# A decoder layer on one core: the B and x projections ahead of C, a new order of the expert stage, and block rows fetched from ScalarE's queue

### What is the reference?

```python
x = _layernorm(x + _L0_attn_ref(x, ...))     # state-space layer (scan) beside an MLP
x = _layernorm(x + _L0_xattn_ref(x, ctx_2048, ...))   # attention, 16 query heads, 4 key heads
x = _layernorm(x + _L0_ffn_ref(x, ...))      # experts
...
scores = _sigmoid(logits)                     # logits: 1024 tokens x 8 experts
topk_w, topk_i = jax.lax.top_k(scores, TOPK)  # TOPK = 2
topk_w = topk_w / jnp.sum(topk_w, axis=-1, keepdims=True)
gate = jax.nn.silu(jnp.einsum('th,eih->tei', xt, wg))
up = jnp.einsum('th,eih->tei', xt, wu)
expert_out = jnp.einsum('tei,ehi->teh', gate * up, wd)
out = jnp.einsum('te,teh->th', comb, expert_out)
sgate = jax.nn.silu(jnp.einsum('th,jih->tji', xt, sg))
sup = jnp.einsum('th,jih->tji', xt, su)
out = out + jnp.einsum('tji,jhi->th', sgate * sup, sd)   # two shared experts
```

### What does the change do?

- State-space layer: B/x is projected before C and copied out before C; at the change of a pair `b_dot_c` of the next pair comes after the output projection.
- Experts, weights: the rest of the tokens' rows and both halves of `split_down` leave POOL; ACT rounds the down weights (`round_dn`), DVE takes the rests. The first tile of a group waits for the gate half of its weights only, and for the up half later.
- Experts, router: `scores` and `choice` come before the groups on DVE; `ranks` comes after the second tile of group 0 and is 2 matmuls where it was 16, with a running sum over batches on DVE in its place; `places`, `owners` and `shares` come in the middle of group 0.
- Experts, order: `turn_block` before the third tile, `round_x`/`rest_x` right after the third tile's `gate`/`gated`, `round_h`/`rest_h` of a group's last tile before the next group's first `gate`/`gated`, the eviction behind `round_x`.
- Rows of block j+2 are fetched on ACT's queue right after `round_x(j)`; SP fetches blocks 0 and 1 alone.
- Tail: the mixes come ahead of the addition of shared expert 1 and stand within group 18; `down` of group 18 writes four banks; the norm is done in three pieces (`ROOTS`).

Cross attention is not touched. The diff, cut to its core:

```diff
@@ project_cbx
+                        pe.wait_ge(m_xs, j * 2)
+                        project(j, bx[:, :], BX0, 2).then_inc(m_xp, 1)
                         pe.wait_ge(m_w, j * 2)
                         for q in range(2):
                             project(j, bc[:, q, :], C0 + 2 * q * P, 2).then_inc(m_cp, 1)
-                        pe.wait_ge(m_xs, j * 2)
-                        project(j, bx[:, :], BX0, 2).then_inc(m_xp, 1)
@@ step
                             project_cbx(j + 1)
-                            b_dot_c(j + 1, 0)
...
                         mm.then_inc(m_out, 1)
+                        if c and not last:
+                            b_dot_c(j + 1, 0)
@@ SP
                 for j in range(NBLK):
                     if j + 4 <= LASTW:
                         load(j + 4)
-                    if j + 2 < NBLK:
-                        rows(j + 2)
                     store(j)
@@ POOL
-                split_down(0)
...
-                for w in range(1, LASTW + 1):
-                    split_down(w)
@@ PE
-                    pe.matmul(bx[0][:, 0:BATCH * E], upper[:, :], flat, start=True, stop=False)
-                    for d in range(1, BATCH):
-                        pe.matmul(bx[0][:, d * E:BATCH * E], ones[:, :], flat[:, 0:(BATCH - d) * E], start=False,
-                                  stop=(d == BATCH - 1))
-                    for b in range(BATCH):
-                        mm = pe.matmul(bx[1][:, 0:E], ones[:, :], sel[:, b, :], start=(b == 0), stop=(b == BATCH - 1))
-                    mm.then_inc(r_pf, 1)
+                    pe.matmul(bx[0][:, 0:BATCH * E], upper[:, :], flat, start=True, stop=True)
+                    pe.matmul(bx[1][:, 0:BATCH * E], ones[:, :], flat, start=True, stop=True).then_inc(r_pf, 1)
...
                     if q:
                         down(q - 1)
-                    gate_up(q, 2)
+                    else:
+                        ranks()
                     if 2 <= q <= NBLK:
                         turn_block(q - 1)
+                    gate_up(q, 2)
@@ ACT
+                def round_dn(w):
...
+                    act.activation(dn_hi[c][:, :, :], dn_raw[c][:, :, :], ACT.Copy).then_inc(w_dh[c], 1)
+
                 def round_x(j):
...
+                    if j + 2 < NBLK:
+
+                        if j == 0:
+                            act.wait_ge(r_scat, 16 * 2 * BATCH)
+                        act.dma_start(x_blk[j % 2][:, :, :],
+                                      xs[(j + 2) * BLK:(j + 3) * BLK, :].rearrange("(s p) d -> p s d", p=P)
+                                      ).then_inc(f_xb[j % 2], 16)
@@ DVE, in a group
+                    elif w <= LASTW:
+                        rest_gu(w, 1)
+                        rest_dn(w)
                     if q in (1, 2):
                         add(q - 1)
+                    if last:
+                        for b in range(2, 6):
+                            mix(b)
+                        for b in range(4):
+                            add_last(b)
+                    gated(IT * q + 2)
+                    if 2 <= q <= NBLK:
+                        rest_x(q - 1)
```

More of the change, by code:

```diff
@@ L733, in copies @@
                         act.wait_ge(m_g, j * 2)
+                        act.wait_ge(m_xp, j + 1)
+                        act.wait_ge(m_yd, j * 2)
+                        act.activation(bx_t[:, :, :], two(bx[:, :]), ACT.Copy).then_inc(m_x, 1)
                         for q in range(2):
@@ L1579, in experts @@
     LASTW = NBLK + 1
+    ROOTS = ((0, 4), (4, 6), (6, 8))
     with ExitStack() as layer:
@@ L1599, in experts @@
         upper = sb("upper_e", [P, P])
+        counts = [sb(f"counts{i}", [P, 4 + BATCH, E]) for i in range(2)]
         ones = sb("ones_e", [P, P])
@@ L2031, in places @@
                     dve.wait_ge(r_pf, 1)
-                    step(dve.tensor_tensor(over[:, :, :], bx[1][:, 0:E, None].broadcast_to([P, E, 4]),
+                    dve.wait_ge(r_pad, 2)
+                    per_b = lambda t: t[:, 0:BATCH * E].rearrange("p (b e) -> p b e", e=E)
+                    step(dve.tensor_copy(counts[0][:, 4:, :], per_b(bx[1])))
+                    for n, d in enumerate((1, 2, 4)):
+                        of, to = counts[n % 2], counts[(n + 1) % 2]
+                        step(dve.tensor_tensor(to[:, 4:, :], of[:, 4:, :], of[:, 4 - d:4 + BATCH - d, :], ALU.add))
+                    run = counts[1]
+                    step(dve.tensor_tensor(over[:, :, :], run[:, 4 + BATCH - 1, :, None].broadcast_to([P, E, 4]),
                                            steps_[:, None, :].broadcast_to([P, E, 4]), ALU.is_gt))
@@ L2121, in _ @@
                         owners()
+                        rest_dn(0)
+                        shares()
+                    elif w <= LASTW:
+                        rest_gu(w, 1)
+                        rest_dn(w)
+                    if q in (1, 2):
+                        add(q - 1)
+                    if last:
+                        for b in range(2, 6):
[3 more added lines that the diff above has]
+                    gated(IT * q + 2)
+                    if 2 <= q <= NBLK:
+                        rest_x(q - 1)
+                    if last:
+                        for b in range(4):
+                            norm_stats(b)
+                    gated(IT * q + 3)
+                    rest_h(IT * q + 2)
+                    if last:
+                        mix(6)
+                        mix(7)
+                        norm(0)
+                    gated(IT * q + 4)
+                    rest_h(IT * q + 3)
                     if q == 1:
-                        shares()
-                        rest_gu(1, 0)
-                        rest_gu(1, 1)
                         rest_x(0)
                 rest_h(IT * NG_ - 1)
-                for b in range(4):
-                    mix(b)
-                for b in range(4):
-                    norm_stats(b)
-                norm(0)
-                add(NG_ - 1)
-                for b in range(4, BATCH):
-                    mix(b)
-                for b in range(4, BATCH):
-                    norm_stats(b)
-                norm(1)
+                for n in (1, 2):
+                    for b in range(*ROOTS[n]):
+                        add_last(b)
+                    for b in range(*ROOTS[n]):
+                        norm_stats(b)
+                for n in (1, 2):
+                    norm(n)
 def _host_arrays(inputs):
```

143 lines of the change are left out of this document (68 added, 75 removed).

### What does the profiler show before the change?

How to read it: one execution, slowest core, us unless ns; L and a number is a source line. 1 busy time by engine, 2 the same in 40 slices (tenths; PEclk the granted TensorE clock), 3 DMA queues, 4 the chain that set the end, 5 groups by cost and what they waited for, 6 DMA issues and landing times. The chain is left out here.

```text
span 869.0 us, 15070 instructions
## 1 busy us (share of the span) xinstructions
PE 734.1 (84%) x4958; PEld 651.7 (75%) x4958; DVE 565.8 (65%) x1145; ACT 434.9 (50%) x985; POOL 445.1 (51%) x549
## 2 busy tenths in 40 slices
PE   5998998467999999999999977957889888899963
PEld 4886666356888888888888856937889788888853
DVE  5874677536788878787878845515666666666326
ACT  4443333146777767777767734213545455454310
POOL 0002556467987778777778725351243342434421
PEclk9999999789999999999999997978999999999986
DMA  8006000140100000000000002354464655640211
GB/s 265 1 1 225 1 1 1 45 166 25 56 8 0 6 0 6 1 6 6 0 0 0 2 1 95 113 191 152 159 210 148 218 164 184 203 155 13 69 40 49
DMA packets 45938, 64.80 MB, mean 75 GB/s; under 512 B 4288, under 2 KB 34880, under 8 KB 45632
## 3 DMA queue, kind: packets, MB, share of 16 engines
q1 hardware_dynamic: 43472, 59.79, 20.8%
q0 software_dynamic: 1536, 4.20, 1.5%
q10 hardware_dynamic: 880, 0.17, 0.1%
HBM read 53.14 MB, written 11.01 MB: 74 GB/s over the span
## 5 line engine op out<-in xcount | busy, mean ns | idle before, releaser
L1883 ACT ACTIVATE sg<-bg 128x256 f32<-128x256 f32 (+1 forms) x95 | 40.6, 429 | 177.6 <-PE bg L63 158.9
L61 PE MATMUL bg<-xb_hi,gu_hi 128*128 128x256 f32 x300 | 89.1, 297 | 30.6 <-issue 24.9
L1959 DVE TENSOR_TENSOR hf<-sg,bg 128x256 f32<-128x256 f32 (+1 forms) x95 | 45.0, 474 | 107.6 <-ACT sg L1883 104.7
L1736 POOL TENSOR_SCALAR dn_hi<-dn_raw 128x1280 fp32r<-128x1280 f32 x17 | 39.2, 2303 | 139.6 <-PE bd L63 138.2
L1201 ACT ACTIVATE prob<-b_s,nb,rs 128x256 f32<-128x256 f32 x128 | 70.8, 560 | 37.5 <-DVE nb L1285 37.0
L62 PE MATMUL bg<-xb_lo,gu_hi 128*128 128x256 f32 x300 | 86.9, 290 | 0.0
L63 PE MATMUL bg<-xb_hi,gu_lo 128*128 128x256 f32 x300 | 86.7, 289 | 0.0
L1386 POOL TENSOR_SCALAR prob<-prob,rec 128x256 f32<-128x256 f32 x128 | 82.7, 664 | 6.3 <-DVE rec L1331 6.3
L61 PEld LDWEIGHTS bg<-xb_hi,gu_hi 128*128 128x128 f32 x300 | 59.5, 198 | 33.3 <-issue 27.3
L61 PE MATMUL bd<-dn_hi,eh_hi 128*128 128x256 f32 x230 | 66.9, 291 | 5.1 <-issue 4.9
L63 PE MATMUL bd<-dn_hi,eh_lo 128*128 128x256 f32 x230 | 66.0, 287 | 0.8 <-issue 0.7
(11 more groups left out here) (291 smaller groups left out, 2613.5 us busy)
## 6 DMA issues: line engine op xcount, KB each, us to landing
gu_raw<-in_gu SPq DMA_DIRECT2D x17, 1280.0 KB
dn_raw<-in_dn SPq DMA_DIRECT2D x17, 640.0 KB
rows_in<-zero SPq DMA_DIRECT2D x1, 3840.0 KB, 13.9
x_blk<-rows_in SPq DMA_DIRECT2D x15, 256.0 KB, 4.9
rows_out<-y_sb SPq DMA_DIRECT2D x30, 128.0 KB, 1.7
wq_raw<-in_wq SPq DMA_DIRECT2D x1, 2048.0 KB, 7.8
wkv_raw<-in_wkv SPq DMA_DIRECT2D x1, 2048.0 KB, 12.4
wo_raw<-in_wo SPq DMA_DIRECT2D x4, 512.0 KB, 3.9
```

Source lines behind the costliest of these rows:

```text
L61: pe.matmul(out, lh, rh, start=first, stop=False)
L1736: pool.tensor_scalar(dh, dr, 1.0, 0.0, ALU.mult, ALU.add).then_inc(w_dh[c], 1)
L1883: act.activation(sg[:, u % 3, 0:width(u)], gate_of(u), ACT.Silu).then_inc(f_sg, 1)
L1959: dve.tensor_tensor(hf[:, u % 3, 0:width(u)], sg[:, u % 3, 0:width(u)], up_of(u), ALU.mult).then_inc(f_h, 1)
```

### How fast was the old version?

| | us |
|---|---|
| runs | 876.58, 873.05, 876.68 |
| median | 876.58 |
| profiled execution | 870.72 |
| its span | 869.0 |
| granted clock, mean of the span | 0.954 |

### What happened to the run time?

Run time went down by 6.0%.

| | us |
|---|---|
| changed kernel, four runs | 821.85, 822.28, 821.23, 823.37 |
| median | 822.07 |
| kernel before, median of the runs beside them | 874.82 |
| ratio, 95% interval | 0.9403, 0.9365 to 0.9441 |
| profiled execution of the changed kernel, its span | 821.85, 820.1 |

The account below looks back on a forecast made before the run. The prediction took PE to set the pace, with each block waiting for DVE's `xb_lo` and DVE for POOL. Its terms, 2.6 + 11.4 + 29.6 + 9.4 = 53.0, from 870.7 gave 817.7, plus 2.3 for spread: 820.0 us, range 807 to 839.

Parts of the forecast that it names:

- State-space layer: State-space layer: PE's wait of 0.87 us for ACT's copy goes at each of three pair changes, 2.6 in all.
- Start of the experts: First tile to block 0: earlier scatter and row fetch bring block 0 to 580, a gain of 11.4 us, ends 0 and 15.9.
- Blocks: Blocks and end of group 2: if `xb_lo` comes in time, PE sets the pace; gain 29.6 us, between 22 and 32.
- 11.45: Blocks: PE's need per block in us, 11.03 as seen in group 16 plus 0.42 for four transposes.
- the rows' fetch on ACT's queue has two blocks' time to land: Blocks: the fetch of rows on ACT's queue has two blocks' time to land; no us of its own.
- Tail: Last `down` to the end: 14.7 us left of 22.4, so 7.7 go; with further waits 9.4 taken, ends 4 and 11.
- PE has further waits in group 18 ... they may go: Tail, group 18: PE's further waits, like the 2.90 us before its last `down`, may go.
- A: Start of the experts: the holds strike DVE in group 0, early gain about 1 us, time 830; chance 0.20.
- B: Blocks: the chain to `xb_lo` sets the blocks, period 12.2 us, cost 10, time 830; chance 0.13.
- C: Blocks: ACT is held by its own row fetches until the rows land, time 847 to 910 us; chance 0.04.
- E: Blocks: the block's wait has another cause, each block keeps its 2.0 us, time 846; chance 0.06.
- D: Tail: mixes and gather hinder each other, 3.5 us, or 7.5 if added in full, time 828; chance 0.12.

Follow-up runs that it names:

- before_ssm: The kernel before with the state-space part of the change alone; span 864.0 us.
- after_ranks_late: The changed kernel with the router's sums, places, owners and shares behind the fifth tile of group 0 again; span 825.3 us.
- after_dn_pool: The changed kernel with the down weights' split back on POOL, the new order and the rows on ACT's queue kept; span 817.6 us.
- before_dn_moved: The kernel before with only the down weights' split taken from POOL to ACT and DVE; span 852.2 us.
- after_mix_last: The changed kernel with mixes 6 and 7 and the first norm behind the last rest of the hidden units; span 822.3 us.
- after_one_gather: The changed kernel with 14 of the 16 gather transfers left out, all mixes reading the first batch's rows; span 810.5 us.
- after_rows_sp: The changed kernel with all rows fetched on SP's queue as before; span 862.6 us.

### Why was the prediction right, and where its steps were not?

The time lies 2.1 above the forecast, and much of that closeness is luck. In the order of the sum the terms gave 1.3 more, 1.8 less, 4.4 more and 6.0 less than forecast, cross attention took 2.0 more, and the 2.3 that was added for the spread wasn't needed: the changed kernel's median lies 0.2 above its profiled execution. What held is the mechanism of the blocks, which gave 34.0 of the 48.9.

**State-space layer: right.** 0.87 forecast at each of three changes; 1.32, 0.94 and 0.95 measured, 3.2 together. The layer ends 3.9 earlier for 2.6 (3.4 in `before_ssm`). The rest lies ahead of the first of these changes: the `bb` there comes 0.9 earlier (0.2 in `before_ssm`).

**Start of the experts: size nearly right, reason only in part.** 11.4 forecast, 9.6 measured (1.5 and 8.1). The scatter moved as worked out: it starts 15.2 after the first tile for 22.2, 7.0 less, where 8.2 less 1.1 were forecast. The fifth tile waits 3.96 for "about 4". That block 0 starts at 579.85 for 580 is in part chance, since the 580 was counted from the instants of the kernel before, without the 2.6 of the state-space layer. And "the scatter and the fetch of the first rows move by as much", which I took to set block 0, is not what bounds it in the changed kernel: the rows have landed 4.4 before PE turns them. (They land 2.8 after their issue, where 4.9 was taken.) In `after_ranks_late`, whose scatter starts within 2 us of that of before, the stage takes 52.3, so 5.5 of the 8.1 come without the earlier scatter. What gave them is that PE no longer waits for the long holds of the earlier trace rows; the longest idle times of DVE and ACT are 7.02 and 6.44 there, ACT's ends with the weights' landing, and DVE's shortly after. Which part of the change did it was not found: `after_dn_pool` still has idle times of 9.39 (ACT) and 5.07 (DVE) during the scatter, and PE doesn't wait for them.

**Blocks: right, a little more than forecast.** 34.0 for 29.6, above the upper end of 32. The term that was mis-sized is PE's need, "11.45": blocks start 11.23 apart, which is 2.9 over 13 blocks. The four transposes take 0.43, for the 0.42 that they were given, but the 11.03 of group 16 held short halts, and it takes 10.80 in the changed kernel. Group 2 gained 2.1 (17.6 to 15.5), not 0.7. The cause in the kernel before was read correctly, for 1.2 of the 2.0, and `before_dn_moved` shows it. Two things the prediction didn't see: the new place of `xb_lo` is enough without moving the split, and "the rows' fetch on ACT's queue has two blocks' time to land" was put down as a cover, when it is the condition of the whole term: with the fetch on SP's queue the same order is 9 us slower than before in the blocks.

**Tail: the step that was mis-sized.** 9.4 forecast, 3.4 measured, below the lower end of 4. From the last `down` on 14.7 were forecast and 15.8 measured. The failed step is "PE has further waits in group 18 ... they may go": they grew. The 2.90 before the last `down` became 4.51, because mixes 6 and 7 and the first norm now stand ahead of the last product; without them it is 2.91 (`after_mix_last`). PE's halts during the gather, which the forecast left out though they stand in the trace of before, come to 5.4 for 3.9. Other executions say the same. In the four kernels with the tail of before the halts come to 1.8 to 3.9 and the last `down` starts 44.9 to 48.8 after group 17; in the five with the changed tail they come to 4.1 to 6.5, and it starts 52.1 to 52.8 after. By the means of these nine the change of the tail is worth 1.1, not 3.4. What the halts cost in the changed kernel, and the clock with them, is at most the 8.1 of `after_one_gather`, in which the mixes need not wait for their rows either.

**The rivals.** A, holds in group 0: not seen (the longest idle times there, 4.01 of DVE and 4.10 of ACT, lie under PE's fifth tile, while PE is busy). B: `xb_lo` has 0.5 to spare, which is just enough. C: fetches cost ACT 0.40 at the most. E: the wait is gone. D, mixes against gather issues, is seen in two issues of 16; the mixes cost the same beside the gather as without it:

```profile
773.69 1.00 DVE L2090 SCALAR_TENSOR_TENSOR acc<-gu_raw,share,acc 128x256 f32<-128x256 f32 x2
...
773.56 0.95 POOL L1746 DMA_INDIRECT gu_raw<-rows_out,slot  x1 [0.30 <-issue]
...
771.95 1.31 POOL L1746 DMA_INDIRECT gu_raw<-rows_out,slot  x1 [0.30 <-issue]
```

Two mixes took 1.00 beside an issue of 0.95, and 3.74 for eight alone. Fourteen issues take 0.94 to 0.99; the one of 1.31 began within an `eh_lo`, and one of 1.20 within a mix, 0.6 us together. The Trainium skill, "SBUF — State Buffer", section "Who interferes with whom", would have VectorE instructions with two inputs in SBUF and GpSimd instructions that read SBUF take turns. That agrees here with `eh_lo` beside POOL's `dn_lo` (1.90 for 0.42 in `after_dn_pool`). Most gather issues beside a mix show none of it.

### What carries over to other kernels?

A stretched instruction costs nothing by itself: look for what stands behind it on its engine that another engine wants next, and move that ahead, before moving work to another engine. When a consumer is moved earlier, look at the whole list of the queue that feeds it; a fetch behind a store that waits for a later stage undoes the gain, and a second queue that is worth nothing in the old order can carry the new one. Undo the parts of a joint change one at a time: here one part was worth 17 us alone and less than 1 us beside the others.

### What was unexpected of the hardware?

- During a train of 16 indirect transfers on POOL, PE begins, 14 to 21 us after the first of them, to go in steps: a few matmuls (one to four in the changed kernel), then 0.2 to 1.8 us idle (2.9 once), with no semaphore to wait for; it goes on until the train ends, or up to 3 us longer. It shows in the gather of all ten kernels that have the unbroken train, before and changed, and in the scatter of the changed ones and of `before_ssm`, at shares of the DMA engines of 0.51, 0.37 and 0.22. In the gather, 14 transfers less, or a break of 4.26 us after eight, and it is gone. How the train does it no run shows. Code loading that comes late is not seen: from 771 to 792, in the gather of the changed kernel, no packet of an instruction queue moves.
- With such steps PE's clock falls: it was full, at 1.00, until 785, while PE was busy 5.00 of 5 us up to 780 and 2.74 from 780 to 785; then 0.69 and 0.63 are granted in two stretches of 5 us, means of its two levels of 1.2 and 2.4 GHz.
- Over the blocks of `after_rows_sp` the clock is 0.92, with one wait of 1.5 to 3.5 per block; in the kernel before, with one of 2.0, it is 0.98.
